# Layer 0 of a two-layer graph network: scans along partitions replaced by tiles of 128 edges that TensorE sums by rank

## The chip, the cores and the metric

The kernel runs on one core of a Trainium2 chip. The metric is the device time of one execution in microseconds; a profiled execution gives the rows shown below.

## The reference

12,500 nodes with 256 features, 200,000 edges sorted by destination, two layers, all in float32. Cut to what matters:

```python
ZU = einsum('nd,kdr->knr', x, U)                  # 4 heads x 16 = 64 numbers a node
zs, zd = ZU[:, src, :], ZU[:, dst, :]
logits = (zs * zd).sum(-1) / 4
exp_l = exp(logits - segment_max(logits, dst)[:, dst])
alpha = exp_l / (segment_sum(exp_l, dst)[:, dst] + 1e-16)
agg = segment_sum(alpha[..., None] * zs, dst)     # layer 0's aggregation
x = layernorm(x + relu(dense(x, agg, U, Dmat) - 0.05))
mean = segment_sum(x[src], dst) / degree          # layer 1's aggregation
x = layernorm(x + relu(mean @ W_l.T + b_l + x @ W_r.T))
```

## The kernel before

The five engines run programs of their own (`sync` is SP's, `gpsimd` POOL's, `tensor` PE's, `scalar` ACT's, `vector` DVE's) and meet at semaphores; each takes its instructions in the order written.

**Prologue.** PE makes zu = x U, 64 numbers for each node, which SP stores as the table `zu_rows`. POOL fetches 98 blocks of destinations (L651, `found`), DVE counts in them where each node's edges begin (L1316, L1317) and from that its rank among the nodes that have edges (`rank_of`, L1387). ACT fills the table `z_at_start` with zeros by 46 transfers (L1000), and POOL scatters zu to the place of each node's first edge (98 scatters, L676).

**Layer 0, edges.** The edges lie partition by partition, 1,564 in each, and are worked in 46 chunks of 34 columns (`edge_chunks`, L1428). For each chunk POOL gathers 34 tiles of zs, one row for each of 128 edges (`gather_zs`, L651); in every second chunk one tile comes row by row from SP (`fetch_zx`, L510) and one from ACT (L1064). SP loads the chunk of `z_at_start` (L516). DVE spreads zd along the columns by 64 scans (L1443), makes products and logits (L1452, L1454), carries the maximum by scans (L1462), and after ACT's exponential sums the weighted rows by 64 scans (L1493). ACT stores each chunk's running sums in `rows0` (L1089). Because a node's edges can lie in two partitions, the partitions' ends are then mended (L1512 to L1568).

**Layer 0, nodes.** POOL gathers each node's last row of `rows0` (98 gathers, L651), DVE normalises (L1580 to L1589), PE applies G, and the layernorm writes x1.

**Beside it.** PE and ACT make the dense part of layer 0 during the edge stage (`background_step`, L841, L851).

**Layer 1** works by tiles of 128 edges: POOL gathers rows of x1, DVE makes one-hot tiles by comparing each edge's local rank with a row 0 to 127 (L1653), PE multiplies (L951), and DVE adds each tile's sums to the window of an accumulator that begins at the tile's first rank (L1673); the ranks are read into registers by a load ahead of them (L1665). The change doesn't touch layer 1's loop.

Of the kernel before, what the change touches and what calls it, by code (L numbers as in the profile page):

```python
# [20 lines left out]
P = 128  # L21
ALU = mybir.AluOpType
ACT = mybir.ActivationFunctionType
AX_X = mybir.AxisListType.X
# [25 lines left out]
def gnn_kernel(nc, x, src, dst, U, Dmat, head_w, W_l, b_l, W_r, out):  # L50
# [14 lines left out]
    C = 34  # L65
    NCH = 46
    COLS = C * NCH
    EP = COLS * P
    ELAST = E - COLS * (P - 1)
    ROW = F + 2 * H  # L70
# [4 lines left out]
    LOOK = 2 * C  # L75
    RB = 16
    TQ = 13
# [15 lines left out]
    NZ = 4  # L93
    NX = 4
    assert FP * FQ == NF and FQ * FW <= C * F and NG * GB == NB and NG % NX == 2 and NCH % 4 == 2 and NCH % 2 == 0 and 0 < ELAST <= COLS and NF * FW == E
    assert E <= EP and D == 2 * P
# [3 lines left out]
    z_at_start = nc.dram_tensor("z_at_start", (EP + NP, F), F32, kind="Internal").ap()  # L100
    rows0 = nc.dram_tensor("rows0", (EP, ROW), F32, kind="Internal").ap()
    x1 = nc.dram_tensor("x1", (NP, D), F32, kind="Internal").ap()
    rank_rows = nc.dram_tensor("rank_rows", (P * TQ,), I32, kind="Internal").ap()
    place_rows = nc.dram_tensor("place_rows", (NP,), BF16, kind="Internal").ap()
# [6 lines left out]
    with ExitStack() as ctx:  # L111
# [13 lines left out]
        BIG = 3 * C * D  # L125
        big = sb("big", [P, BIG])
        acc = big[:, 0:KD * RANKS].rearrange("p (k r) -> p k r", k=KD)
        at = [0]

        def in_big(words):  # L130
            at[0] += words
            assert at[0] <= BIG
            return big[:, at[0] - words:at[0]]


        regA = in_big(4 * C * F)
        dst_i = regA[:, 2 * C * F:2 * C * F + COLS + 2].bitcast(I32)
        zero = regA[:, C * F:2 * C * F]
        zs = [regA[:, s * C * F:(s + 1) * C * F].rearrange("p (c f) -> p c f", f=F) for s in range(2)]
        zd = [regA[:, (2 + s) * C * F:(3 + s) * C * F].rearrange("p (c f) -> p c f", f=F) for s in range(2)]  # L140
        zu = in_big(NB * F).rearrange("p (b f) -> p b f", f=F)
        fence = regA[0:FP, 3 * C * F:3 * C * F + FQ * FW].bitcast(I32).rearrange("p (c j) -> p c j", j=FW)
        hot_lo = in_big(FQ * P // 2)[0:FP, :].bitcast(BF16).rearrange("p (c j) -> p c j", j=P)
        hot_hi = in_big(FQ * NB // 2)[0:FP, :].bitcast(BF16).rearrange("p (c j) -> p c j", j=NB)
        rows0_words = in_big(2 * C * ROW)
        row0 = [rows0_words[:, s * C * ROW:(s + 1) * C * ROW].rearrange("p (c f) -> p c f", f=ROW) for s in range(2)]

        col_i = rows0_words[:, 0:COLS].bitcast(I32)
        same, ends = (rows0_words[:, k * COLS:(k + 1) * COLS] for k in (1, 2))
        at_weights = at[0]  # L150
        Wraw = in_big(2 * KD * D).rearrange("p (w k n) -> p w k n", w=2, k=KD)
        Dm = in_big(KD * D).rearrange("p (k n) -> p k n", k=KD)
        DtD = in_big(KD * D).rearrange("p (k n) -> p k n", k=KD)

        at_node = [0]
# [6 lines left out]
        def for_group(at):  # L162
            return big[:, at:at + GB * D].rearrange("p (b f) -> p b f", f=D)
# [3 lines left out]
        normed = [for_nodes(GB * D).rearrange("p (b f) -> p b f", f=D) for s in range(2)]  # L167
        assert at_node[0] <= C * D and 4 * C * F <= C * D


        STAGED = at_node[0]
        assert STAGED <= RANKS
        yg = [for_group(C * D + u * GB * D) for u in range(NX)]
        at_third = C * D + NX * GB * D
        assert at_third <= 2 * C * D and at_third + GB * D <= at_weights - 2 * C * ROW
        assert at_weights >= 2 * C * D and at_weights + GB * D <= BIG


        HN, XG, SI, KP, LT = 4 * GB * D, 2 * GB * D, COLS + LOOK, COLS, P * TQ
# [5 lines left out]
        src_i = lower[:, at_src:at_keep].bitcast(I32)  # L185
        keep = lower[:, at_keep:at_local]
# [3 lines left out]
        xn = xg + [for_group(at_third), for_group(at_weights)]  # L190
        hg, ng1 = ([hn[:, (2 * k + s) * GB * D:(2 * k + s + 1) * GB * D].rearrange("p (b f) -> p b f", f=D)
                    for s in range(2)] for k in range(2))

        found = hn[:, 0:NB * FW].bitcast(I32).rearrange("p (b j) -> p b j", j=FW)
        ng0 = [n.rearrange("p b f -> p (b f)")[:, 0:GB * ROW].rearrange("p (b f) -> p b f", f=ROW) for n in ng1]

        at_tiles = GB * D
        dst_q = hn[:, at_tiles:at_tiles + QE + 1].bitcast(I32)
        src_q = hn[:, at_tiles + QE + 1:at_tiles + 2 * QE + 1].bitcast(I32)
        starts = hn[:, at_tiles + 2 * QE + 1:at_tiles + 3 * QE + 1]  # L200
        ranks = hn[:, at_tiles + 1:at_tiles + QE + 1]


# [10 lines left out]
        rank_row = lower[0:1, at_keep:at_keep + NT].bitcast(I32)  # L214
# [6 lines left out]
        spread = [sb(f"spread{k}", [P, GB, P]) for k in range(2)]  # L221
# [68 lines left out]
        got = scratch[:, 0:D]  # L290
# [1465 lines left out]
```

## Time and profile before

| | us |
|---|---|
| median of 3 runs | 4433.0 (4426.71 to 4439.68) |
| the profiled execution | 4432.2 |
| its span, first to last instruction | 4430.4 |
| POOL busy | 3233.0 |
| DVE busy | 2433.7 |
| PE busy | 1785.8 |
| ACT busy | 414.6 |

The span is what the trace covers; 1.8 us of the execution lie around it. Busy times add up to more than the span, since engines work beside each other, and none of them alone is the time: which engine ends last is different from stage to stage. Line numbers are those of the kernel before unless a sentence speaks of the changed one. A DVE scan stands in the program's order as SCALAR_TENSOR_TENSOR and in the trace as TENSOR_TENSOR_SCAN.

### The profile page before, as it was taken

How to read it: one execution, taken by the hardware profiler on the slowest of the kernel's cores; microseconds unless marked ns; L12 is line 12 of the kernel's file. 1: busy time of each engine (PE TensorE's matmuls, PEld its weight loads, DVE VectorE, ACT ScalarE, POOL GpSimd, SP SyncE). 2: the span in 40 equal slices, each digit the busy share in tenths (PEclk: the TensorE clock that was granted, in tenths of full speed). 3: DMA queues.
4: the chain of work that ended last, by engine and by line, in shares of the span. 5: the costliest groups of instructions: out<-in, count | busy, mean ns of one | idle time of the engine just before them, and what ended most of it. 6: DMA issues, size and time to landing. Idle time of an engine off the chain costs nothing.

```text
span 4430.4 us, 70311 instructions
## 1 busy us (share of the span) xinstructions
PE 1785.8 (40%) x9371; PEld 1504.3 (34%) x9371; DVE 2433.7 (55%) x9895; ACT 414.6 (9%) x1039; POOL 3233.0 (73%) x3450
## 2 busy tenths in 40 slices
PE   6401111211211000000086667666666666766578
PEld 5400100100100000000044556555556555665567
DVE  2206666666666666566666444544544444454458
ACT  2100100100100000000034000000000000000015
POOL 6677777777777777777665777777777777777764
PEclk7555555655655555555588787887877888788889
DMA  9903343343343332332466444444444444444448
GB/s 346 346 26 115 99 124 99 102 132 87 109 125 87 101 91 70 95 88 78 136 196 187 127 127 120 117 127 127 127 127 127 126 127 113 124 126 127 134 145 276
DMA packets 351491, 583.19 MB, mean 132 GB/s; under 512 B 107712, under 2 KB 255527, under 8 KB 333361
## 3 DMA queue, kind: packets, MB, share of 16 engines
q0 software_dynamic: 130448, 257.42, 22.2%
q1 hardware_dynamic: 159759, 182.56, 13.1%
q10 hardware_dynamic: 60818, 139.20, 8.4%
q14 instruction: 444, 3.64, 0.3%
q8 instruction: 22, 0.36, 0.0%
HBM read 412.11 MB, written 166.73 MB: 131 GB/s over the span
## 4 chain that ended last, share of the span: by engine, by line
POOL 48%; issue 22%; DMA 9%; PE 9%; ACTq 7%; DVE 3%; ACT 2%; POOLq 0%; SPq 0%; DVEq 0%
POOL sb_lower L651 24%; POOL sb_big L651 21%; ACTq L1064 6%; DMA sb_lower<-x,sb_idx_tiles 4%; PE ps_V L951 3%; POOL z_at_start L676 2%; PE ps_O L851 2%; DMA z_at_start<-sb_big 1%; DMA sb_lower<-in_x_dram 1%; ACTq L1061 1%; PE ps_V L792 1%; DMA sb_lower<-rows,sb_nidx 1%; ACT sb_lower L1038 1%; DVE sb_big L1673 1%; DMA out_dram<-sb_lower 0%
## 5 line engine op out<-in xcount | busy, mean ns | idle before, releaser
L651 POOL DMA_INDIRECT sb_big<-zu_rows,sb_idx x1520 | 1438.8, 947 | 478.9 <-issue 460.3
L651 POOL DMA_INDIRECT sb_lower<-x,sb_idx_tiles x1505 | 1423.9, 946 | 486.8 <-issue 444.9
L951 PE MATMUL ps_V<-sb_lower 128*128 128x128 f32 x6252 | 1009.3, 330 | 651.3 <-DMA sb_lower<-x,sb_idx_tiles 504.7
L951 PEld LDWEIGHTS ps_V<-sb_lower 128*128 128x128 f32 x6252 | 958.0, 241 | 715.0 <-DMA sb_lower<-x,sb_idx_tiles 553.1
L1673 DVE TENSOR_TENSOR sb_big<-ps_V,sb_big 128x256 f32 x1563 | 662.4, 424 | 850.3 <-PE ps_V L951 682.5
L841 PE MATMUL ps_T<-sb_ident,sb_lower 128*128 128x128 f32 x392 | 95.6, 334 | 1054.6 <-ACT sb_tileT L1032 602.1
L841 PEld LDWEIGHTS ps_T<-sb_ident,sb_lower 128*128 128x128 f32 x392 | 62.0, 174 | 1077.3 <-ACT sb_tileT L1032 607.7
L1493 DVE TENSOR_TENSOR_SCAN sb_big<-ps_E,sb_big 128x34 f32<-128x34 f32 x2944 | 355.3, 202 | 1.6
L1443 DVE TENSOR_TENSOR_SCAN ps_V<-ps_V,sb_big 128x34 f32<-128x34 f32 x2944 | 354.7, 208 | 0.0
L1452 DVE TENSOR_TENSOR sb_big<-ps_V,sb_big 128x2176 f32<-128x2176 f32 x46 | 111.5, 2424 | 389.5 <-DMA sb_big<-zu_rows,sb_idx 389.5
L1653 DVE TENSOR_TENSOR sb_lower<-ps_E,sb_lower 128x512 f32<-128x512 f32 x391 | 268.1, 686 | 80.6 <-issue 61.5
L882 PE MATMUL ps_T<-sb_ident,sb_scratch 128*64 128x128 f32 x4 | 1.1, 422 | 765.6 <-DVE sb_scratch L1524 765.6
L882 PEld LDWEIGHTS ps_T<-sb_ident,sb_scratch 128*64 128x64 f32 x4 | 0.5, 160 | 766.1 <-DVE sb_scratch L1524 766.0
L1032 ACT COPY sb_tileT<-ps_T 128x256 f32<-128x256 f32 x196 | 72.5, 370 | 1423.6 <-PE ps_T L841 721.7
L1477 DVE TENSOR_TENSOR sb_big<-sb_big,ps_E 128x2176 f32<-128x2176 f32 x46 | 111.4, 2421 | 135.7 <-ACT ps_E L1080 135.7
L851 PE MATMUL ps_O<-sb_M,sb_tileT 128*128 128x256 f32 x392 | 131.3, 465 | 29.6 <-ACT sb_lower L1038 27.4
L851 PE MATMUL ps_O<-sb_WT,sb_tileT 128*128 128x256 f32 x392 | 138.5, 486 | 0.0
L651 POOL DMA_INDIRECT sb_lower<-in_dst_dram,sb_frow_i x98 | 95.8, 977 | 49.3 <-issue 29.6
L676 POOL DMA_INDIRECT z_at_start<-sb_big,sb_scat_i x98 | 95.5, 975 | 33.6 <-issue 33.6
L651 POOL DMA_INDIRECT sb_lower<-rows,sb_nidx x98 | 93.2, 951 | 31.6 <-issue 26.5
L1454 DVE TENSOR_REDUCE sb_logit<-sb_big 128x136 f32<-128x2176 f32 x46 | 111.4, 2421 | 1.6
L851 PEld LDWEIGHTS ps_O<-sb_M,sb_tileT 128*128 128x128 f32 x392 | 80.0, 227 | 62.8 <-ACT sb_lower L1038 41.0
(272 smaller groups left out, 1958.9 us busy)
## 6 DMA issues: line engine op xcount, KB each, us to landing
sb_lower<-x ACTq DMA_DIRECT2D x3712, 1.0 KB
sb_lower<-x SPq DMA_DIRECT2D x3712, 1.0 KB
rows<-sb_big ACTq DMA_DIRECT2D x46, 1224.0 KB
z_at_start<-sb_big ACTq DMA_DIRECT2D x46, 1088.0 KB, 9.8
sb_big<-z_at_start SPq DMA_DIRECT2D x46, 1088.0 KB, 6.4
sb_zx<-zu_rows SPq DMA_DIRECT2D x2816, 0.2 KB
sb_zx_act<-zu_rows ACTq DMA_DIRECT2D x2816, 0.2 KB
sb_lower<-in_x_dram SPq DMA_DIRECT2D x36, 768.0 KB, 7.6
```

The costliest lines, as they stand in the source:

```text
L651: pool.indirect_dma_start(to, None, table, bass.IndirectOffsetOnAxis(ap=index.bitcast(U32), axis=0), **more).then_inc(done, 16)
L676: pool.indirect_dma_start(z_at_start, bass.IndirectOffsetOnAxis(ap=scat_i[:, b:b + 1].bitcast(U32), axis=0), zu[:, b, :], None).then_inc(z ...
L841: mm = pe.transpose(T[0][:, k * P:(k + 1) * P], xg[0][:, b, k * P:(k + 1) * P], ident[:, :])
L851: mm = pe.matmul(o, tileT[m % 2][:, k * P:(k + 1) * P], right_of[:, k, :], start=(layer == 0 and k == 0), stop=(k == KD - 1))
L951: mm = pe.matmul(tile_sums[m % 2][j][:, h, :], rows[:, h * P:(h + 1) * P], tile_hot[m % 2][:, j, :], start=True, stop=True)
L1064: act.dma_start(zx_act[p0 + k:p0 + k + 1, :].bitcast(U8), z_bytes[:, bass.ds(at_byte, 4 * F)]).then_inc(act_fetched, 16)
L1443: ins = dve.tensor_tensor_scan(zd_full[:, :, f], kp_ps, zd[s][:, :, f], 0.0, ALU.mult, ALU.add)
L1452: dve.tensor_tensor(zd[s], zd_full, zs[s], ALU.mult).then_inc(product_done, 1)
L1454: dve.tensor_reduce(logit[:, :, :].rearrange("p h c -> p c h"), zd[s].rearrange("p c (h r) -> p c h r", r=R), AX_X, ALU.add).then_inc(zd_u ...
L1493: ins = dve.tensor_tensor_scan(row0[s][:, :, f], ex[:, 0, f // R, :], zs[s][:, :, f], 0.0, ALU.mult, ALU.add)
L1653: dve.tensor_tensor(tile_hot[m % 2], iota_ps.unsqueeze(1).broadcast_to([P, BT, P]), localT[:, bass.ds(IT * i + BT * m, BT)].unsqueeze(2).b ...
L1673: dve.tensor_tensor(window, tile_sums[m % 2][j], window, ALU.add).then_inc(acc_step, 1)
```

## The change

Layer 0's edges are worked as layer 1's are: 1,563 tiles of 128 edges, in 98 batches of 16 tiles, 7 iterations of 14 batches. For each batch:

- POOL gathers 16 tiles of zs into one of 7 buffers, after DVE has finished the batch that used it 7 batches before (`gather_batch`). In batch 4 of every 7, one tile is fetched row by row by SP and one by ACT, in portions of 16 or 32 rows over several batches.
- SP loads 16 windows of a new table `zc_rows` (zu in order of rank), each beginning at a tile's first rank, the edges' local ranks spread over the partitions, and the flags that say where segments begin (`batch_tables`).
- DVE makes one-hot tiles both ways (`match_rows`, `match_ranks`); PE multiplies the windows by them, which gives zd (`spread_rows`); DVE makes products and logits; PE turns the logits so that a head and a tile are a partition (64 x 128); two scans give each segment's maximum within a tile; the maximum is carried from tile to tile in two small steps through PE (`head_of`, `of_head`); ACT makes the exponential; PE turns the weights back; DVE makes weighted rows `wz` with their weights (68 columns).
- PE sums the 16 weighted tiles of a batch by rank during the next batch (`sum_group`, 4 groups of 4 matmuls), and DVE adds them to windows of `acc0` (68 x 128), each window first scaled by `beta`, the correction of the carried maximum (`add_group`).

`z_at_start` with its fills, scatters and loads, `rows0` with its stores, the mend and the 98 gathers of last rows go. New in the prologue: the tile tables are made and stored before the edges (they were made anyway, for layer 1), and `zc_rows` is made by 28 comparisons, 98 dependent window copies and 99 transposes. In the node stage POOL copies 98 windows of `acc0` and makes the 14 one-hot groups that spread them over nodes; DVE normalises them in 4 steps for each group of 7 blocks. PE's background is cut into steps of 7 batches. Cut to the core:

```diff
-            def gather_zs(i, s):
-                pool.wait_ge(idx_ready[s], i + 1)
-                wait(pool, sums_done[s], i)
+            def gather_batch(i, m):
+                n, k = NBZ * i + m, m % ZS
+                pool.wait_ge(idx0_ready, n + 1)
+                if not isinstance(n, int) or n >= ZS:
+                    pool.wait_ge(wz_made, n - ZS + 1)
...
+                tiles = NT - (NN - 1) * BZ if is_last(i, m) else BZ - 2 if k == SP_BATCH else BZ
+                for t in range(tiles):
+                    gather(zs[k][:, t, :], zu_rows, idx0[:, m, t:t + 1], z_gathered[k])
...
+            def sum_group(i, m, g):
...
+                wait(pe, acc0_step, BZ * n + GZ * g - GZ)
...
+            BG_STEPS = ((), (0,), (1,), (2,), (3, 4), (5,), (6, 7))
+            def batch(i, m):
...
+                sums(0)
+                sums(1)
+                pe.wait_ge(logits_made, n + 1)
+                pe.transpose(lt_ps, lg[:, :], ident[:, :]).then_inc(lt_made, 1)
+                sums(2)
+                pe.wait_ge(ends_made, n + 1)
+                pe.matmul(last_ps, head_of[:, :], ends2[:, :, :], start=True, stop=True).then_inc(last_made, 1)
+                for b in BG_STEPS[m % ZS]:
+                    background_step(0, 2 * i + m // ZS, b)
+                sums(3)
+                pe.wait_ge(max_carried, n + 1)
+                pe.matmul(cp_ps, of_head[:, :], carried_max[y][:, 0:BZ], start=True, stop=True).then_inc(cp_made, 1)
...
+            def add_group(i, m, g, at_rank):
...
+                    window = acc0[:, bass.ds(at_rank[t % 8], P)]
+                    dve.scalar_tensor_tensor(out=window, in0=window, scalar=beta[y][:, t:t + 1], in1=sums0[t % 8],
+                                             op0=ALU.mult, op1=ALU.add).then_inc(acc0_step, 1)
```

DVE in the edge stage of the kernel before: one chunk of 34 columns, from the products to the last scan (`ps_E` holds the exponentials, `zs_gathered` is POOL's signal).

```order
126 L1452 TENSOR_TENSOR sb_big<-ps_V,sb_big 128x2176 [waits zs_gathered0]
127 L1454 TENSOR_REDUCE sb_logit<-sb_big 128x34x4 [waits product_done]
128 L1462 SCALAR_TENSOR_TENSOR sb_mx<-ps_V,sb_mx,sb_logit 128x34 [waits limits_made,zd_used0]
129 L1462 SCALAR_TENSOR_TENSOR sb_mx<-ps_V,sb_mx,sb_logit 128x34 x3
130 L1467 TENSOR_TENSOR ps_E<-sb_mx,ps_V 128x136 [waits max_done]
131 L1469 TENSOR_TENSOR ps_E<-sb_logit,sb_mx 128x136
132 L1472 TENSOR_TENSOR ps_E<-ps_E,sb_mx 128x136 [waits restart_added]
133 L1477 TENSOR_TENSOR sb_big<-sb_big,ps_E 128x2176 [waits exp_done]
```

These are 8 of the chunk's rows; the 64 scans that spread zd stand ahead of them, the 64 that sum the weighted rows behind.

The same place in the changed kernel, the middle of one batch on DVE: the end of a group of window adds, the carried maximum, and the step that waits for PE (`cp_made`).

```order
628 L1503 ISA [waits acc0_step]
629 L1503 SCALAR_TENSOR_TENSOR sb_big<-sb_big,sb_beta,ps_V 68x128
630 L1548 COPY sb_carried_max<-sb_carried_max 4x1 [waits max_carried]
631 L1550 COPY sb_kept<-ps_V 4x16 [waits last_made]
632 L1551 SCALAR_TENSOR_TENSOR sb_carried_max<-sb_kept,sb_carried_max,ps_V 4x16 [waits chain]
633 L1475 TENSOR_SCALAR sb_lower<-sb_lower,sb_node 128x1024 [waits zd_made,locals_loaded0]
634 L1556 TENSOR_TENSOR sb_cp_wide<-ps_V,sb_mask_t 64x16 [waits cp_made]
635 L1557 TENSOR_REDUCE sb_cp<-sb_cp_wide 64x1 [waits chain]
636 L1558 SCALAR_TENSOR_TENSOR sb_lower<-sb_lower,sb_cp 64x128 [waits chain]
637 L1560 SCALAR_TENSOR_TENSOR sb_lower<-sb_lower,sb_cp 64x1 [waits chain]
```

A few large steps on 128 partitions have become some 40 smaller ones, and DVE, which in a chunk waited for POOL and once for ACT, now waits several times in each batch for PE and for itself.

PE in the changed kernel, from the transposed logits to the carried maximum, in a batch with two background steps (L868, L878); L901 are the sums of the batch before, and in the kernel before PE had in this stage only the rows that are now L868 and L878.

```order
246 L918 MATMUL ps_V<-sb_ident,sb_lg 64x128 [waits logits_made]
247 L901 MATMUL ps_V<-sb_big 68x128 [waits acc0_step]
248 L901 MATMUL ps_V<-sb_big 68x128 x3
249 L922 MATMUL ps_V<-sb_ends,sb_head_of 4x32 [waits ends_made]
250 L868 MATMUL ps_T<-sb_ident,sb_lower 128x128 [waits bg_copied0]
251 L868 MATMUL ps_T<-sb_ident,sb_lower 128x128
252 L878 MATMUL ps_O<-sb_M,sb_tileT 128x256 [waits bg_copied0,bg_out0]
253 L878 MATMUL ps_O<-sb_M,sb_tileT 128x256
...
258 L901 MATMUL ps_V<-sb_big 68x128 [waits acc0_step]
259 L901 MATMUL ps_V<-sb_big 68x128 x3
260 L927 MATMUL ps_V<-sb_carried_max,sb_of_head 64x16 [waits max_carried]
```

The background steps and the last group of sums stand ahead of the small matmul on which DVE's row 634 waits.

## Rows read from the trace of the kernel before

**Rows 1.** The page's busy times and the chain that ended last, by line.
```profile
PE 1785.8 (40%) x9371; PEld 1504.3 (34%) x9371; DVE 2433.7 (55%) x9895; ACT 414.6 (9%) x1039; POOL 3233.0 (73%) x3450
...
POOL sb_lower L651 24%; POOL sb_big L651 21%; ACTq L1064 6%; DMA sb_lower<-x,sb_idx_tiles 4%; PE ps_V L951 3%; POOL z_at_start L676 2%; PE ps_O L851 2%; DMA z_at_start<-sb_big 1%; DMA sb_lower<-in_x_dram 1%; ACTq L1061 1%; PE ps_V L792 1%; DMA sb_lower<-rows,sb_nidx 1%; ACT sb_lower L1038 1%; DVE sb_big L1673 1%; DMA out_dram<-sb_lower 0%
```
**Rows 2.** Busy time by stretch: edge stage, layer 1 (its columns in the first line).
```profile
core 0: us, PE busy (x) PEld busy (x) DVE busy (x) ACT busy (x) POOL busy (x), PEclk, DMA share, GB/s
2000.00:2100.00 100.00, 0.00 (x0) 0.00 (x0) 69.11 (x389) 3.82 (x13) 75.60 (x81) 0.50 0.28 75
2600.00:2800.00 200.00, 130.98 (x746) 117.16 (x746) 97.83 (x223) 7.70 (x22) 151.16 (x161) 0.80 0.45 129
```
**Rows 3.** POOL's timeline (start, length, idle before and its releaser).
```profile
152.32 0.94 POOL L651 DMA_INDIRECT sb_lower<-in_dst_dram,sb_frow_i  x1 [0.30 <-issue]
168.86 0.94 POOL L651 DMA_INDIRECT sb_big<-zu_rows,sb_idx  x1 [15.59 <-DMA zu_rows<-sb_big]
200.09 0.94 POOL L651 DMA_INDIRECT sb_big<-zu_rows,sb_idx  x1 [0.30 <-issue]
216.37 1.49 POOL L676 DMA_INDIRECT z_at_start<-sb_big,sb_scat_i  x1 [1.98 <-issue]
2386.48 0.94 POOL L651 DMA_INDIRECT sb_lower<-x,sb_idx_tiles  x1 [27.91 <-DMA x<-sb_big]
```
**Rows 4.** POOL's operations by line (count, busy us, mean ns, idle before).
```profile
L651 POOL DMA_INDIRECT sb_lower<-rows,sb_nidx x98 | 93.2, 951 | 31.6 <-issue 26.5 <-DVE sb_nidx L1578 2.4 <-DMA rows<-sb_scratch,sb_end_i 2.1
L741 POOL COPY sb_tileT<-sb_big 128x256 f32 x56 | 24.6, 475 | 26.2 <-PE ps_T L974 10.6 <-DVE sb_big L1673 9.4 <-PE ps_E L974 5.4
```
**Rows 5.** DVE's operations by line and shape.
```profile
L1653 DVE TENSOR_TENSOR sb_lower<-ps_E,sb_lower 128x512 f32<-128x512 f32 x391 | 268.1, 686 | 80.6 <-issue 61.5 <-DVE sb_rank_now L1658 12.7 <-PE ps_V L951 6.5
L1454 DVE TENSOR_REDUCE sb_logit<-sb_big 128x136 f32<-128x2176 f32 x46 | 111.4, 2421 | 1.6
L1317 DVE TENSOR_REDUCE sb_fcount<-sb_scratch 128x7 f32<-128x448 f32 x14 | 8.7, 620 | 0.5
L1437 DVE SCALAR_TENSOR_TENSOR sb_big<-ps_V,sb_lower,sb_big 128x64 f32<-128x64 f32 x46 | 12.6, 275 | 0.0
L1715 DVE SCALAR_TENSOR_TENSOR sb_lower<-ps_V,sb_inv,sb_lower 128x256 f32<-128x256 f32 x70 | 30.7, 471 | 0.0
L1533 DVE TENSOR_TENSOR_SCAN sb_scratch<-sb_scratch,ps_T 64x128 f32<-64x128 f32 x1 | 0.4, 411 | 0.0
```
**Rows 6.** DVE's timeline: prologue, last scans of layer 0, window adds of layer 1.
```profile
165.87 0.62 DVE L1317 TENSOR_REDUCE sb_fcount<-sb_scratch 128x7 f32<-128x448 f32 x1
200.20 0.43 DVE L1350 TENSOR_SCALAR sb_M<-sb_M 128x512 f32<-128x512 f32 x1
215.96 1.02 DVE L1404 CAST sb_lower<-sb_lower 128x1664 f32<-128x1664 int32 x1
2213.59 7.71 DVE L1493 TENSOR_TENSOR_SCAN sb_big<-ps_E,sb_big 128x34 f32<-128x34 f32 x64
2706.55 2.08 DVE L1673 TENSOR_TENSOR sb_big<-ps_V,sb_big 128x256 f32 x4
2708.99 0.69 DVE L1653 TENSOR_TENSOR sb_lower<-ps_E,sb_lower 128x512 f32<-128x512 f32 x1 [0.36 <-issue]
```
**Rows 7.** PE's timeline: background steps at 621 us, sums in layer 1.
```profile
621.39 0.69 PE L841 MATMUL ps_T<-sb_ident,sb_lower 128*128 128x128 f32 x2 [41.95 <-ACT sb_tileT L1032]
621.87 1.92 PE L851 MATMUL ps_O<-sb_M,sb_tileT 128*128 128x256 f32 x4
628.87 0.38 PE L841 MATMUL ps_T<-sb_ident,sb_lower 128*128 128x128 f32 x2
629.60 1.13 PE L851 MATMUL ps_O<-sb_M,sb_tileT 128*128 128x256 f32 x4 [0.35 <-ACT sb_lower L1038]
2704.28 2.02 PE L951 MATMUL ps_V<-sb_lower 128*128 128x128 f32 x16 [1.96 <-DVE sb_lower L1653]
```
**Rows 8.** SP's queue: one tile fetched row by row.
```profile
590.00 52.58 SPq L510 DMA_DIRECT2D sb_zx<-zu_rows  x128
```

More of the change, by code:

```diff
@@ new lines, in spread_places, with ranks_of @@
+            def spread_places(c):
+                pool.wait_ge(places_loaded[c % 2], 16 * (c // 2 + 1))
+                pool.tensor_scalar(spread[c % 2][:, :, :], places[c % 2][:, :, :], node[:, 0:1], None, ALU.is_equal
+                                   ).then_inc(spread_made, 1)
+            def ranks_of(layer, g):
+                at_rank = [pool.alloc_register(f"rank{layer}_{g}_{k}") for k in range(GB + 1)]
+                pool.load(at_rank, rank_of_i[0:1, g, :])
+                return [pool.snap(r, donate=True, min_val=0, max_val=N) for r in at_rank]
@@ L734, in _ @@
             for g in range(NG):
-                at_rank = [pool.alloc_register(f"rank{g}_{k}") for k in range(GB + 1)]
-                pool.load(at_rank, rank_of_i[0:1, g, :])
-                at_rank = [pool.snap(r, donate=True, min_val=0, max_val=N) for r in at_rank]
+                at_rank = ranks_of(1, g)
                 for q in range(NQ):
@@ L910, in dense @@
                     mm.then_inc(n_made[0], 1)
-            def warm_up(n):
-                pe.wait_ge(bg_out[0], GB * NG)
-                pe.wait_ge(mend_dma, 32)
-                for k in range(n):
-                    pe.matmul(O[0], M[:, 0, 0:P], M[:, :, :].rearrange("p k n -> p (k n)"), start=True, stop=True)
-            warm_up(18)
+                    if not (isinstance(t, int) and g == NG - 1):
+                        turn_windows(g + 1, q)
+            for q in range(NQ):
+                turn_windows(0, q)
             node_groups_of(pe, dense)
@@ L1121, in std @@
+            act.wait_ge(rows_scaled, 4)
+            act.wait_ge(zu_stored, 16 * NG)
+            stage_rows0(0)
+            fetch_rows0(0, 0)
+            iterations(act, lambda i: [batch(i, m) for m in range(NBZ)])
             def std(layer, g, s):
@@ new lines, in _ @@
+            dve.wait_ge(ranks_loaded, 16)
+            for half in range(2):
+                match_rows(0, 0, half)
+            match_ranks(0, 0)
+            dve.wait_ge(acc0_cleared, 1)
+            products(0, 0, 0)
+            iterations(dve, lambda i: [batch(i, m) for m in range(NBZ)])
+            for g in range(4):
+                if g % 2 == 0:
+                    at_rank = at_ranks(rank_now0[0:1, BZ * (NBZ - 1) + 4 * g:BZ * (NBZ - 1) + 4 * g + 8], 8)
+                add_group(NIZ - 1, NBZ - 1, g, at_rank)
```

1172 lines of the change are left out of this document (582 added, 590 removed).

## The prediction

> **What bounds the kernel now.** I read the page's busy times first, then the chain that ended last, then each stage's stretch. POOL is the busiest engine, and the chain is led by its gathers: 24% of the span in layer 1's, 21% in layer 0's [rows 1]. In the edge stage of layer 0 100 us hold 81 gathers, so 1.25 us each, of which 0.95 are shown busy and 0.30 as issue: POOL never rests, while DVE is busy for 69 us and PE for none [rows 2]. Every DVE product waits for gathers, none of them for DVE. Layer 1's stretch has nearly the same pace, 161 instructions in 200 us, with PE busy for 131 at a granted clock of 0.80 [rows 2]. Layer 0's milestones are: the last block of destinations fetched at 153.3 us, the first gather of zs at 168.86, the last scan ended at 2213.59 + 7.71 = 2221.3, and layer 1's first gather at 2386.48 [rows 3, 6]. The change leaves layer 1's loop as it is, so it is worth what it does to that last number.
>
> **The change, part by part.**
>
> *POOL.* It loses 98 scatters and 98 gathers of last rows, at 1.25 us each 123 us a piece [rows 4], and gets 15 more gathers of zs (1,535 for 1,520). A batch has 1535/98 = 15.66 gathers: 15.66 x 1.25 = 19.6 us. It can start at 153.5, as soon as the destinations are fetched, and fill seven buffers, 110 gathers, by 291. Then it needs DVE's release of batch 0.
>
> *When DVE can start its batches.* Counting ends at 166.5 [rows 6], ranks follow about 5 us later, at 171. Then come 14 rounds that make `zc_rows`: two comparisons of 128x512 and 128x384 (0.69 and 0.55 by the 128x512 row, 0.61 and 0.47 when run one behind the other), a rank load of 0.36 and seven dependent copies at about 0.40, their 0.27 for 128 columns and 0.13 between dependent steps, as below, with a handoff of 0.4: some 4.7 a round, 65 in all, to 236. 99 transposes in 13 groups at an estimated 2.6 a group (eight at 0.19, a copy and two handoffs) take 34, to 270; the last store, the ranks, 16 loads on SP at 0.41 (52.58/128) [rows 8], their landing and the first spread 23 more. Start: 293, with 20 either way.
>
> *One batch on DVE.* Fixed cost about 0.155 us and 1.04 ns a column, from 620 ns for 448 columns and 2,421 for 2,176 [rows 5].
> - Products: 2 x 128x512 from PSUM at 0.69 [rows 5]: 1.37.
> - Reduction of 1,024 columns: 1.22, between the two rows named.
> - 16 window adds of 68x128. Layer 1's are 128x256 and four take 2.08, so with 0.424 for one the pitch is 0.55, 0.13 over the operation [rows 6]. The scaled form takes 0.275 for 64 columns and 0.471 for 256 [rows 5], so 0.34 for 128; pitch 0.47, four in 1.75, sixteen in 7.0. Two loads of ranks at 0.36, the gap ahead of the comparison in layer 1 [rows 6]: 7.7 in all.
> - Two scans of 64x128 at 0.41, the second overlapped [rows 5]: 0.76.
> - `match_rows`, 2 x 1,024 columns: unseen in this form. Nearest is a scalar operation of 128x512 within SBUF in 0.43 [rows 6], at half the rate's cost: 0.69 each; at full rate 1.22. I take the first, 1.4, as it is the same kind: one tensor, SBUF to SBUF; the other end adds 1.05.
> - `match_ranks`, 2,048 columns: 0.69 + 1,536 x 1.04 ns = 2.3.
> - The weighted rows, 1,024 columns: 1.22.
> - 14 small operations at 0.2 to 0.3, six waiting for the one before: 2.7.
>
> Sum 18.7. That is just under POOL's 19.6, and DVE has nothing to spare: 98 batches mean that 1 us a batch is 98 us.
>
> *What of PE's work DVE waits for.* Four results are wanted in a batch. Three have cover: while PE turns logits DVE adds four windows, and while ACT and PE turn the weights DVE has eight adds, `match_rows`, a product and `match_ranks`, some 8 us. The fourth, the carried maximum, has little. The last four sums may not begin before the second group of window adds has ended, and DVE then has only the two small steps and one `match_rows`, 1.15 us. In that time PE must finish its background steps, four sums and a small matmul, with three handoffs of about 0.35, the wait shown ahead of a background matmul [rows 7].
> - PE at 2.4 GHz: a background step repeats every 1.7 (0.38 + 1.13 and a wait) and a group of adds covers one; two of seven batches have two steps and lose 1.55, 0.44 a batch. Sums 0.5 (four of 16 in 2.02) + matmul 0.3 + handoffs 1.05 - 1.15 = 0.7. Together 1.15.
> - PE at 1.2 GHz: a step costs 0.69 + 1.92 = 2.6; four batches lose 0.75, two lose 3.35, 1.4 a batch; the rest 1.3, as sums and matmul take about 0.6 longer. Together 2.7, and with a us for handoffs that are no longer covered 3.7.
>
> The bounds are 0, if everything overlaps, and 3.7. Layer 1 mixes matmuls and waits as this stage will, at a granted 0.80 [rows 2], which is 0.6 of the time at the upper level: 0.6 x 1.15 + 0.4 x 2.7 = 1.8. I take 1.8; a batch is 20.5, so DVE with PE, and no longer POOL, sets the pace.
>
> *Other queues.* SP issues 21 table transfers a batch at 0.4 and 128 rows in 7 batches at 0.41: 17 us a batch, 22 to 24 in the batches with 32 rows, where it runs behind by a few us against a lead of about 10. ACT's rows take 13 us after its exponential and end before it is next asked. I cost both at nothing; without that lead the window loads would be late by 3 us in three of seven batches, 1.3 on the mean. The zero fill and 46 stores hid beside other work, so nothing is gained there beyond the 15.6 us that POOL waited for `zu_rows` [rows 3], which are spent before DVE can start.
>
> *Nodes.* Before, 165 us from the last scan to layer 1's first gather, of which 98 gathers and about 14 of mending. Now POOL has 98 copies of under 0.48 [rows 4] and 14 one-hot groups, about 80, and no longer leads. DVE has four chains of three small steps a group, 2.6 for 1.5 before, on top of its own sums and statistics: about 10.5 a group, 147, with 28 at the end [rows 3] and the first group 5: 180, so 15 more.
>
> *Sum.* 293 + 98 x 20.5 = 2302; the last batch's window adds 10, so 2312; nodes 180: layer 1 starts at 2492, 105 later than 2386.5. On the profiled execution's 4432.2 that is 4537; the median of the runs is 0.8 higher: **4538**.
>
> **Rivals.**
> 1. *The waits for PE are covered, and DVE alone sets the pace.* Then a batch is 18.7, and 98 x 1.8 = 176 less: 4362, faster. For it: the background matmuls that began at 621.87 took 1.92, those at 629.60 1.13 [rows 7], so PE does not need a full queue to come to the upper level; the removed 196 POOL operations and the mend are real. Against it: the sums behind the second group of adds. It decides from 20.5 - 105/98 = 19.4 us a batch down. POOL cannot stop it: seven buffers full at 291, 91 batches at 19.6 from the release at 313 end at 2093, before DVE's 2126.
> 2. *PE stays at 1.2 GHz.* In the edge stage the granted clock was 0.50 with PE idle [rows 2], and no row shows it with short bursts and waits on DVE. Then 18.7 + 3.7 = 22.4 a batch: 186 more, 4724.
> 3. *DVE holds up POOL's gathers.* The scatter at 216.37 took 1.49, a gather 0.94, where the cast of 215.96 to 216.98 was already running; the gather of 200.09, begun before a scalar operation at 200.20, took its 0.94, and the operation its 0.43 [rows 3, 6]. `match_rows` is of that kind, twice 0.69 a batch: at most 1.4 more, 21.0 a batch for POOL; 313 + 91 x 21.0 + 20 = 2244, nodes 180: 38 later, 4471 even if DVE waits for nothing. With a half of that the batch is 20.3, 64 us less, 4407. The Trainium skill, "SBUF — State Buffer", section "Who interferes with whom", says that DVE in such a mode and GpSimd take one pair of ports in turn, whoever issues first for the whole instruction; by that rule the scatter's delay agrees, but the unhurt operation at 200.20 doesn't show the other half.
> 4. *Nothing moves*: gains of POOL and losses of DVE cancel, at 19.3 to 19.5 a batch.
>
> **Numbers.** A measurement of this kernel tells about 0.3%, 13 us, from no change. The forecast (19.6 to 21.5 a batch, 4450 to 4636) gets 0.41, the slow PE (above that) 0.15, the covered waits 0.34, a hold-up of POOL 0.06 (half of it slower, a third faster), an exact cancelling 0.04. Faster 0.36, same 0.06, slower 0.58. The likeliest case's own range is 4450 to 4636. For 8 in 10 the range must reach to both the first and the second rival: **4350 to 4725**.
>
> **What would show it.** Right: POOL's gathers of zs start near 153 and from about 290 on pause once a batch, their releaser DVE's weighted rows; DVE is busy over 85% in the edge stage; its largest wait is at the first step after the carried maximum (L1556), released by PE L927; DVE's batches begin near 293 and repeat every 20 to 21 us; layer 1 starts near 2490. Wrong: gathers without pauses at 1.25, or DVE waiting at the products for gathers (the first rival or the third); a granted clock of 0.5 to 0.6 in this stage (the second); waits of PE for `zc_rows` windows, which would mean that SP's queue leads.

## The result: 5.3% slower, and SP's queue, not DVE with PE, sets the pace

The changed kernel takes 4669.0 us (median of 3, 4668.28 to 4671.1) against 4433.0: ratio 1.0533, 95% interval 1.0508 to 1.0558. Forecast were 4538 and slower; the sign was right, but 236 us were lost where 105 were forecast. The profiled execution takes 4671.1 us, with a span of 4669.3.

The page's busy times and the start of the chain that ended last, of the changed kernel:

```profile
PE 3086.6 (66%) x16875; PEld 2694.2 (58%) x16875; DVE 2797.4 (60%) x6997; ACT 443.8 (10%) x1018; POOL 3160.4 (68%) x3375
...
SPq 26%; POOL 26%; issue 21%; PE 11%; DVE 8%; DMA 5%; DVEq 1%; ACT 1%; POOLq 0%; ACTq 0%
```

A quarter of the chain is SP's queue, which had 0% of the chain of before:

```profile
POOL 48%; issue 22%; DMA 9%; PE 9%; ACTq 7%; DVE 3%; ACT 2%; POOLq 0%; SPq 0%; DVEq 0%
```

Milestones of the changed kernel, from POOL's and DVE's timelines (start, length, idle before): first gather of zs, first and last reduction of a batch, the last window adds, layer 1's first gather.

```profile
156.26 0.94 POOL L660 DMA_INDIRECT sb_big<-zu_rows,sb_idx  x1 [0.31 <-issue]
275.50 1.22 DVE L1534 TENSOR_REDUCE sb_lg<-sb_lower 128x64 f32<-128x1024 f32 x1
2426.89 1.22 DVE L1534 TENSOR_REDUCE sb_lg<-sb_lower 128x64 f32<-128x1024 f32 x1
2452.53 1.77 DVE L1503 SCALAR_TENSOR_TENSOR sb_big<-sb_big,sb_beta,ps_V 68x128 f32 x4 [0.20 <-DVE sb_big L1503]
2626.42 1.04 POOL L660 DMA_INDIRECT sb_lower<-x,sb_idx_tiles  x1 [31.67 <-DMA x<-sb_lower]
```

Layer 1 starts at 2626.4 in place of 2386.5 [rows 3], 240 later, and takes as long as before (4669.3 - 2626.4 = 2042.9, before 2043.9), so all of it was lost ahead of layer 1. A batch takes (2426.89 - 275.50)/97 = 22.18 us, forecast 20.5. What DVE waits for there, in total us, times and longest, from 270 to 2,420 us:

```profile
DVE sb_lower L1475 <- DMA sb_big<-local_rows: 154.3, 24, 11.6
DVE sb_lower L1475 <- DMA sb_lower<-local_rows: 146.2, 34, 11.3
DVE sb_big L1503 <- issue: 62.5, 100, 1.5
DVE sb_cp_wide L1556 <- PE ps_V L927: 45.1, 45, 2.3
```

300 us of waits, 3.1 a batch, are for the spread local ranks (`local_rows`), which SP issues behind the 16 windows; the wait for PE that the forecast was about (L1556) is 45 us, 0.46 a batch. (The `issue` line is DVE reading ranks into registers ahead of the window adds, some 0.6 us once a batch; the forecast has two such loads at 0.36 in its batch.) SP's queue shows why the ranks are late (start, length, operations):

```profile
1810.34 12.45 SPq L517 DMA_DIRECT2D sb_big<-zu_rows  x32
1824.24 10.52 SPq L530 DMA_DIRECT2D sb_lower<-zc_rows  x16
1834.97 0.35 SPq L531 DMA_DIRECT2D sb_big<-local_rows  x1
1835.51 1.72 SPq L535 DMA_DIRECT2D sb_lower<-flag_rows  x4
1838.34 12.36 SPq L517 DMA_DIRECT2D sb_big<-zu_rows  x32
...
1856.20 8.10 SPq L530 DMA_DIRECT2D sb_lower<-zc_rows  x16
1864.51 0.33 SPq L531 DMA_DIRECT2D sb_lower<-local_rows  x1
```

From the windows at 1824.24 to those at 1856.20 are 32 us, for one batch's tables, 32 rows and a background load. DVE's operation that needs the ranks issued at 1864.51 begins at 1868.61, after 8.54 us of idling, of which 4.1 lie behind the issue:

```profile
1859.85 0.23 DVE L1551 TENSOR_TENSOR_SCAN sb_carried_max<-sb_kept,sb_carried_max,ps_V 4x16 f32<-4x16 f32 x1
1868.61 0.76 DVE L1475 TENSOR_SCALAR sb_lower<-sb_lower,sb_node 128x1024 f32<-128x1024 bf16 x1 [8.54 <-DMA sb_lower<-local_rows]
```

By place among 7 batches the mean is 20.7, 28.8, 26.5, 19.1, 19.8, 19.0 and 21.4 us: the second and third follow portions of 32 rows. In the whole edge stage SP waits for DVE only 105 us of 2,150.

### The profile page after: what moved, and what is told of

Read it like the earlier page. It is cut to its first block, busy times and chain, and to the rows that moved or that the text cites. A ratio compares the mean times of both kernels' runs of the same rounds, so it can differ in the third digit from the quotient of the medians.

```text
span 4669.3 us, 89295 instructions
## 1 busy us (share of the span) xinstructions
PE 3086.6 (66%) x16875; PEld 2694.2 (58%) x16875; DVE 2797.4 (60%) x6997; ACT 443.8 (10%) x1018; POOL 3160.4 (68%) x3375
## 3 DMA queue, kind: packets, MB, share of 16 engines
q0 software_dynamic: 124496, 250.97, 20.5%
q1 hardware_dynamic: 417263, 247.36, 18.8%
## 4 chain that ended last, share of the span: by engine, by line
SPq 26%; POOL 26%; issue 21%; PE 11%; DVE 8%; DMA 5%; DVEq 1%; ACT 1%; POOLq 0%; ACTq 0%
POOL sb_lower L660 26%; SPq L530 10%; SPq L517 9%; PE ps_V L901 3%; DMA sb_lower<-x,sb_idx_tiles 3%; PE ps_V L1009 2%; DVE sb_big L1503 2%; SPq L514 2%; SPq L535 2%; SPq L525 2%; PE ps_O L878 1%; DVE sb_big L1574 1%; DMA sb_lower<-local_rows 1%; SPq L531 1%; ACT sb_lower L1155 1%
## 5 line engine op out<-in xcount | busy, mean ns | idle before, releaser
L1009 PEld LDWEIGHTS ps_V<-sb_lower 128*128 128x128 f32 x6252 | 950.2, 239 | 716.8 <-DMA sb_lower<-x,sb_idx_tiles 571.4
L890 PE MATMUL ps_V<-sb_lower 128*128 128x64 f32 x3136 | 612.3, 377 | 448.4 <-DVE sb_lower L1475 278.1
L890 PEld LDWEIGHTS ps_V<-sb_lower 128*128 128x128 f32 x3136 | 582.7, 287 | 460.8 <-issue 459.4
L901 PE MATMUL ps_V<-sb_big 128*68 128x128 f32 x3136 | 612.1, 369 | 251.4 <-DVEq L1579 190.4
L901 PEld LDWEIGHTS ps_V<-sb_big 128*68 128x68 f32 x3136 | 537.0, 201 | 323.5 <-issue 319.9
L1503 DVE SCALAR_TENSOR_TENSOR sb_big<-sb_big,sb_beta,ps_V 68x128 f32 x1568 | 537.0, 342 | 238.3 <-issue 64.5
L1480 DVE TENSOR_TENSOR sb_big<-ps_E,sb_lower 128x2048 f32<-128x2048 f32 x98 | 223.4, 2280 | 0.8 <-issue 0.8
L1475 DVE TENSOR_SCALAR sb_lower<-sb_lower,sb_node 128x1024 f32<-128x1024 bf16 x98 | 75.1, 767 | 182.0 <-DMA sb_lower<-local_rows 182.0
L1494 DVE TENSOR_TENSOR sb_lower<-ps_V,sb_big 128x512 f32<-128x512 f32 x196 | 134.3, 685 | 24.4 <-issue 15.6
L878 PE MATMUL ps_O<-sb_WT,sb_tileT 128*128 128x256 f32 x392 | 138.4, 486 | 0.0
L868 PE MATMUL ps_T<-sb_ident,sb_lower 128*128 128x128 f32 x392 | 91.8, 321 | 57.1 <-DMA sb_lower<-in_x_dram 35.3
L1534 DVE TENSOR_REDUCE sb_lg<-sb_lower 128x64 f32<-128x1024 f32 x98 | 119.7, 1221 | 3.3
L1574 DVE TENSOR_TENSOR sb_big<-sb_big,ps_V 128x1024 f32<-128x1024 f32 x98 | 118.2, 1206 | 0.0
```

Of the source, the lines that this page charges most:

```text
L878: mm = pe.matmul(o, tileT[m % 2][:, k * P:(k + 1) * P], right_of[:, k, :], start=(layer == 0 and k == 0), stop=(k == KD - 1))
L890: mm = pe.matmul(zd_ps[:, t - HZ * half, :], ot[:, t, :], zw[y][:, t, :], start=True, stop=True)
L901: mm = pe.matmul(sums0[t % 8], wz[:, t, :], hot0[y][:, t, :], start=True, stop=True)
L1009: mm = pe.matmul(tile_sums[m % 2][j][:, h, :], rows[:, h * P:(h + 1) * P], tile_hot[m % 2][:, j, :], start=True, stop=True)
L1480: dve.tensor_tensor(hot0[y], iota_ps.unsqueeze(1).broadcast_to([P, BZ, P]), localT[:, bass.ds(BZ * n, BZ)].unsqueeze(2).broadcast_to([P, B ...
L1503: dve.scalar_tensor_tensor(out=window, in0=window, scalar=beta[y][:, t:t + 1], in1=sums0[t % 8], op0=ALU.mult, op1=ALU.add).then_inc(acc0_ ...
```

## Experiments

Each run's own kernel of before is the base of its ratio. "A batch" is the distance from the first to the last reduction of a batch, divided by 97. A round is 7 batches.

| run | us | a batch, us |
|---|---|---|
| changed kernel | 4669.0 | 22.18 |
| short_windows | 4651.1 | 21.96 |
| no_act_rows | 4667.0 | 22.13 |
| sp_rows_spread | 4600.6 | 21.27 |
| sp_spread_flags_by_act | 4454.7 | 19.71 |
| sp_half_rows | 4441.7 | 19.81 |
| pool_fetches_sp_tile | 4412.7 | 19.48 |
| sums_late | 4407.2 | 19.52 |
| rows_shared | 4384.8 | 19.29 |
| fewer_gathers | 4387.5 | 19.31 |
| fewer_gathers_bg_late | 4420.4 | 19.66 |
| fewer_gathers_sums_late | 4330.5 | 18.77 |
| no_match_rows | 4354.3 | 18.88 |

**pool_fetches_sp_tile.** SP's rows are taken away; POOL gathers that tile. From here on it is called the run without SP rows.

```diff
-                    if j < len(PORTIONS):
-                        fetch_rows(0, zs[SP_BATCH][:, BZ - 1, :], zu_rows, F, zrow_fetched, *PORTIONS[j])
...
-                tiles = NT - (NN - 1) * BZ if is_last(i, m) else BZ - 2 if k == SP_BATCH else BZ
+                tiles = NT - (NN - 1) * BZ if is_last(i, m) else BZ - 1 if k == SP_BATCH else BZ
```

> The changed kernel, but SP fetches no rows in layer 0: POOL gathers that tile with the other 15 (ACT still fetches its one). Theory A (SP's queue sets the pace: in the trace of the changed kernel DVE waits 289 us at L1475 for the spread local ranks that SP issues late, and a round of 7 batches takes 155 us): SP loses 128 rows at 0.39 us and their register loads, some 8 us a batch, DVE's waits at L1475 go, and a batch falls from 22.2 to DVE's own 19.0 to 19.4; 98 x 2.9 = 280 us less, so 4370 to 4420. Theory B (the forecast: DVE with its waits for PE sets the pace): a batch stays at 21 or more, 4600 to 4670. Theory C (POOL's gathers would be next): 15.8 gathers at 1.25 us, 19.8 a batch, but with seven buffers of lead POOL does not bind before the last batch, so C differs from A only if the gathers get slower.

Measured: 4412.65 us, 0.9931 of before (0.9908 to 0.9954), 19.5 a batch. The waits for ranks are gone, and SP waits for DVE 601 us from 300 to 2,160. What DVE still waits for, from 300 to 2,080 us:

```profile
DVE sb_cp_wide L1547 <- PE ps_V L919: 72.6, 86, 2.2
DVE sb_big L1494 <- issue: 54.3, 95, 0.7
DVE sb_idx L1572 <- DVE sb_beta L1569: 17.8, 72, 0.3
```

So SP's rows alone turn a kernel that is 0.7% faster than before into one that is 5.3% slower. Theory B falls.

**short_windows.** Each window load brings a quarter of its rows.

```diff
-                    sp.dma_start(zw[y][:, t, :], zc_rows[bass.ds(at_rank[t], P), :]).then_inc(zw_loaded[y], 16)
+                    sp.dma_start(zw[y][0:32, t, :], zc_rows[bass.ds(at_rank[t], 32), :]).then_inc(zw_loaded[y], 16)
```

> The changed kernel, but each of SP's 16 window loads of a batch brings 32 of its 128 rows, so 8 KB and 32 packets in place of 32 KB and 128; the rest of zd's rows is left out of the computation. The number of SP's instructions is the same. If SP's issue time sets the pace: a batch stays at 21.5 to 22.2 (4600 to 4670) unless the issue of one load gets shorter with its rows, which its pitch (0.51 to 0.66 us for a window, 0.39 for a single row) will show. If the DMA engines' work on small packets is what is late: landing is earlier, a batch falls to 19.5 to 20, some 4400 to 4450.

Measured: 4651.11, one run, 21.96 a batch. A quarter of the windows' bytes and packets changes next to nothing: it is not the DMA engines' work on the windows that is late. The load of the ranks itself was left as it is.

**no_act_rows.** POOL gathers ACT's tile.

```diff
-                if j < 3:
-                    fetch_rows0(k, 32 * (j + 1))
```

> The changed kernel, but ACT fetches no rows in layer 0 and POOL gathers that tile; SP's rows stay. If SP's queue sets the pace, POOL has 2 us a batch to spare and the time stays within 0.5% of the changed kernel, 4650 to 4690. If POOL's gathers or the rows that ACT fetches late matter, it moves: POOL's 1.25 us more in 7 batches would be 17 us in all, slower; ACT's exponential coming sooner would be faster by what DVE waits for it, now next to nothing.

Measured: 4667.03, one run: within 0.1% of the changed kernel. While SP sets the pace, ACT's tile is worth nothing.

**sp_rows_spread.** The same rows on SP, in other batches: 16, 16, 16, 16, 32, 0 and 32 behind the tables of the seven.

```diff
-            PORTIONS = ((0, 32), (32, 32), (64, 32), (96, 16), (112, 16))
+            PORTIONS = ((32, 16), (48, 16), (64, 16), (80, 16), (96, 32))
...
+                        fetch_rows(0, zs[SP_BATCH][:, BZ - 1, :], zu_rows, F, zrow_fetched, 0, 32)
```

> The changed kernel with the same SP instructions, but SP's 128 rows lie 32, 16, 16, 16, 16, 32 over six of seven batches in place of 32, 32, 32, 16, 16 over five. If SP's queue as a whole is full (its waits for DVE are 105 us of 2,150 in the edge stage, so 147 of 155 us a round are its own): a batch falls to 21.0 to 21.5 at best, 4550 to 4620. If only the crowded batches are late (28.8 and 26.5 us in the second and third of seven, 19 to 21 in the others): 19.5 to 20, some 4400 to 4450. If DVE and PE set the pace: no change.

Measured: 4600.57, 1.0355 of before (1.0319 to 1.0392), 21.27 a batch: the queue as a whole is full. SP's waits from 300 to 2,080 us, and batches with 16 rows, with 32 and with none:

```profile
SPq L530 <- DVE sb_lower L1566: 23.9, 12, 2.4
```
```profile
1822.92 8.46 SPq L530 DMA_DIRECT2D sb_lower<-zc_rows  x16
...
1841.71 8.53 SPq L530 DMA_DIRECT2D sb_lower<-zc_rows  x16
...
1867.69 8.49 SPq L530 DMA_DIRECT2D sb_lower<-zc_rows  x16
1876.39 0.35 SPq L531 DMA_DIRECT2D sb_big<-local_rows  x1
1876.92 1.72 SPq L535 DMA_DIRECT2D sb_lower<-flag_rows  x4
1878.80 0.57 SPq L507 DMA_DIRECT2D sb_stage<-sb_row_bytes  x1
1882.67 8.12 SPq L530 DMA_DIRECT2D sb_lower<-zc_rows  x16
```

18.8, 26.0 and 15.0 us. Of the 15.0 without rows 2.1 are one of the 12 waits for DVE, from the end of the register load at 1880.40 to 1882.52. The other 12.9 are SP's own: windows 8.5, or 0.53 each where I had 0.4, ranks, flags and row indices 2.6, and the rest reading registers and gaps. By pitch from one instruction to the next a round is 148 us: windows 61.5, rows 44, the register loads ahead of the windows 11.5 (1.4 each, and SP's few waits) and of the rows 8.5 (1.07 for 16), flags 14, other transfers and loops 8.

**sp_half_rows.** From the second round on SP fetches 64 rows.

```diff
+            FEWER = ((0, 16), (16, 16), (32, 16), (48, 16), (0, 0))
```

> The changed kernel, but from the second round of 7 batches on SP fetches 64 of its 128 rows (four portions of 16); the other 64 keep the rows of an earlier round, so part of one tile in 112 is not computed from its own edges. Theory A (SP's queue, worked out from the run with spread rows: 148 us a round, of which rows 53): SP needs 148 - 26 = 122 us a round, 17.4 a batch, and its fullest batches about 19.5, so DVE's waits at L1475 all but vanish and a batch is 19.3 to 19.6, 4390 to 4420, as without any SP rows. If the cost were linear in the rows without a threshold: half way between 4413 and 4669, some 4540.

Measured: 4441.74, one run, above the 4390 to 4420 expected, because the first round keeps all rows and takes 158.7 us in place of some 137. After it a batch takes 19.6. There is a threshold, as theory A has it: half the rows bring all but the first round back.

**sp_spread_flags_by_act.** The spread rows, and ACT issues the flags.

```diff
-                for h in range(H):
-                    sp.dma_start(fl[y][h * BZ:(h + 1) * BZ].rearrange("t k e -> t (k e)"), flag_rows[bass.ds(n * BZ, BZ), :]
+                if not isinstance(n, int) or n + 2 < NN:
+                    load_flags(n + 2, m % 2)
```

> The run with SP's rows spread over six batches, and ACT instead of SP issues the four flag loads of a batch, behind its exponential; nothing is left out. Theory A: SP needs 148 - 14 = 134 us a round, 19.1 a batch, just under DVE's 19.3; waits at L1475 fall from 225 us to under 50 and a batch to 19.3 to 19.8, so 4390 to 4430. With two of 112 tiles not gathered by POOL it can beat the run without SP rows by at most 18 us. If something other than SP's issue time makes the tables late: a batch stays near 21.

Measured: 4454.66, 1.0019 (1.0002 to 1.0036). A batch takes 19.71, as expected, and 14 us a round off SP's queue gave 146 us against the run with spread rows. The same transfers were made, by another issuer, so it is SP's issuing that is late. The time is 25 us above what I expected, of which 15 are that this kernel fetches 32 rows ahead of the first batch, which starts at 290 in place of 275. The waits for ranks fell from 225 us to 67, not under 50.

**fewer_gathers**, **fewer_gathers_bg_late**, **fewer_gathers_sums_late.** These measure the forecast's own term, DVE with its waits for PE, with POOL and SP out of the way: SP fetches no rows, and from the second round on POOL gathers 12 of a batch's 16 tiles. The second run also moves the background steps on PE, the third the last sums:

```diff
+                if not (isinstance(i, int) and i == 0) and not is_last(i, m):
+                    tiles = 12
```
```diff
-                for b in BG_STEPS[m % ZS]:
-                    background_step(0, 2 * i + m // ZS, b)
                 sums(3)
...
+                for b in BG_STEPS[m % ZS]:
+                    background_step(0, 2 * i + m // ZS, b)
```
```diff
-                sums(3)
                 pe.wait_ge(max_carried, n + 1)
                 pe.matmul(cp_ps, of_head[:, :], carried_max[y][:, 0:BZ], start=True, stop=True).then_inc(cp_made, 1)
+                sums(3)
```

> The run without SP rows, and from the second round on POOL gathers 12 of a batch's 16 tiles (the rest keep the rows of an earlier round, so a quarter of zs is not the edges' own). It measures the forecast's term alone, DVE with its waits for PE, with neither POOL (12 x 1.29 = 15.5 us a batch) nor SP (13.5) near it. The forecast: 18.7 of DVE and 1.8 of waits for PE, 20.5 a batch. The run without SP rows had 0.8 us of waits for PE: then 19.0 to 19.3 a batch. If POOL's late gathers were what held that run at 19.5, this one is faster by up to 0.5 a batch, 50 us.

> The run with 12 gathers a batch, and PE takes its background steps behind the carried maximum and the first spread instead of ahead of the last sums; nothing else is moved. If the waits at the step after the carried maximum come from the background steps that stand ahead of it: they fall from 0.8 us a batch to 0.4, the batches with two steps lose their 2 us, 30 to 50 us in all. If they come from the window adds that the last sums wait for: no change.

> The run with 12 gathers a batch (a quarter of zs keeps the rows of an earlier round), and the last four sums behind the carried maximum. With POOL out of the way: a batch falls from 19.3 to 18.6 to 18.8, 4320 to 4340, if the sums are what DVE waited for; if it is the handoff to PE itself, 19.1 to 19.3 and 4370 to 4390.

Measured: 19.31, 19.66 and 18.77 us a batch (one run each). The step that waits for the carried maximum, in the first and the third run, from 300 to 2,080 us:

```profile
DVE sb_cp_wide L1553 <- PE ps_V L921: 72.1, 83, 2.3
```
```profile
DVE sb_cp_wide L1553 <- PE ps_V L920: 20.7, 26, 1.3
```

With the background moved the wait stays (66 us) and others come, so it did not cause it; with the sums moved it falls from 0.78 to 0.22 a batch. The last sums, which wait for the second group of window adds, are most of what DVE waited for: moving them took 0.54 us off a batch, and the whole wait was 0.78, where the forecast had 1.8.

**sums_late.** The same move of the sums in the run without SP rows.

> The run without SP rows, and PE makes the carried maximum's small matmul before the last four sums of the batch before, not behind them; nothing is left out. If the wait at the step after the carried maximum (0.8 us a batch in that run) comes from the sums, which may not begin before the second group of window adds has ended: it falls to 0.2 or less, and DVE's floor from 19.3 to 18.7. But POOL had no pause there, 1,549 gathers at 1.288 us from 156 to 2,149 us, so the time may fall by no more than 10 to 20 us, 4395 to 4410. If POOL is not what holds that run, by 50 us, 4360.

Measured: 4407.2, 0.9939 (0.9918 to 0.9961), the same as without the move. DVE's floor fell, and the wait moved to the gathers:

```profile
DVE sb_lower L1485 <- DMA sb_big<-zu_rows,sb_idx: 68.1, 36, 3.0
...
DVE sb_cp_wide L1547 <- PE ps_V L918: 16.3, 26, 1.0
```

**no_match_rows.** What slows POOL's gathers in the run without SP rows. DVE makes the one-hot tiles that spread zd for the first batch only.

```diff
+                if isinstance(n, int) and n == 0:
...
+                else:
+                    dve.sem_inc(ot_made, 1)
```

> The run without SP rows, and DVE makes the one-hot tiles that spread zd only for the first batch (2 x 128x1024 a batch are left out; zd of the later batches is spread by the first batch's ranks). In that run a gather takes 1.288 us from one to the next instead of the 1.249 of the kernel before, and 102 of the 129 gathers that began during this operation took some 0.4 us longer, 40 us in all. If the operation holds up the gathers (third rival): their pitch falls to 1.255 to 1.265 and the last gather of zs comes at 2,100 to 2,115 instead of 2,149; time 4360 to 4385. If the slower gathers come of something else (the DMA engines' packets, SP's transfers): the pitch stays at 1.28 to 1.29, and the time at 4400 to 4415, since POOL had no pause.

Measured: 4354.26, one run. The pitch of the gathers falls to 1.250, the value of before, and the last comes at 2,091.5, both a little below what was expected, as is the time. DVE's own batch is shorter here too, so the pitch, not the time, is the evidence. In the run without SP rows, a gather and the `match_rows` (L1467) that runs when it begins, and a gather in this run:

```profile
1805.25 1.26 POOL L652 DMA_INDIRECT sb_big<-zu_rows,sb_idx  x1 [0.30 <-issue]
```
```profile
1804.94 0.75 DVE L1467 TENSOR_SCALAR sb_lower<-sb_lower,sb_node 128x1024 f32<-128x1024 bf16 x1
```
```profile
1806.45 0.94 POOL L652 DMA_INDIRECT sb_big<-zu_rows,sb_idx  x1 [0.30 <-issue]
```

**rows_shared.** Nothing is left out: SP takes 80 rows, ACT 176, in portions of 16 and 32, and the last sums stand behind the carried maximum.

```diff
-            PORTIONS = ((0, 32), (32, 32), (64, 32), (96, 16), (112, 16))
+            PORTIONS = ((0, 16), (16, 16), (32, 16), (48, 16), (64, 16))
...
+                elif j == 3:
+                    fetch_rows2(k, 112, 16)
...
+                        fetch_rows2(k + 1, 80, 32)
```

> The changed kernel with the last four sums behind the carried maximum, and its two row-by-row tiles shared anew: SP takes 80 rows in portions of 16, ACT 176; POOL gathers 1,535 tiles; nothing is left out. Theory A: SP needs 148 - 17 - 3 = 128 us a round, 18.3 a batch, less than DVE's 18.7; POOL has 14 gathers less than in the run without SP rows, 18 us. So 4380 to 4400, faster than both kernels. If SP still runs late in the five batches with rows (12.7 of tables, 6.5 of rows, 3.3 of background in one): waits at L1475 of 50 to 150 us and 4410 to 4450.

Measured: 4384.81, 0.9891 of before (0.9868 to 0.9914): faster than both kernels. DVE waits for the spread ranks 29 us from 300 to 2,140 (17.4 and 11.9 in the two buffers), POOL gathers from 156 to 2,129 without a pause, and that is what now bounds the edge stage.

## Why the prediction had the sign by luck and the size wrong

- **The sign: luck.** The forecast was slower because of DVE's waits for PE, and gave 19.4 us a batch as the point from which the change is faster. That mechanism alone takes 19.31, and the run without SP rows is 0.7% faster than before. The change is slower by a term that the forecast put at nothing.
- **SP's queue: the step that failed.** "17 us a batch, 22 to 24 in the batches with 32 rows, ... I cost both at nothing." The kind of the danger was named and priced at 1.3 a batch without its lead, but the term was mis-sized: SP needs 148/7 = 21.1 us a batch (2 us a round of waits included), not 17, and 26 with 32 rows. The terms given, 21 x 0.4 and 128 x 0.41 / 7, make only 15.9. I took the pitch of a row fetch, 0.41, for a window load, which takes 0.55 with its address, and counted no register loads ahead of the windows (1.4 a batch). Against a DVE batch of 19.3 that is no lead that runs short now and then, but a full queue. It also should have been a rival of its own: a queue at 17 of 20 on the mean and above in three of seven deserved a time. In runs: 22.18 with SP's rows, 19.48 without.
- **The start and the nodes.** Batches began at 275 (forecast 293, within the 20 given), and from the last window adds, 2454.3, to layer 1 were 172 us (forecast 180). Together 25 us better than forecast.
- **DVE's own batch: right.** Forecast 18.7; with POOL and SP out of the way 19.31 less 0.78 of waits for PE is 18.5.
- **The wait for PE: right place, mis-sized.** It is where I put it, at the step after the carried maximum, and the last sums cause most of it, as the third experiment of that group shows. But it is 0.8, not 1.8. I weighed the two clock levels by layer 1's mean. In the trace of the run without SP rows PE is at the lower level (granted 0.50) behind its longest pauses, in sums for which DVE waits 2.5 us in all (300 to 2,080 us), and at the upper one (1.00) by the time the carried maximum comes:

```profile
1818.20 3.65 PE L893 MATMUL ps_V<-sb_big 128*68 128x128 f32 x16 [1.77 <-DVEq L1570]
...
1825.30 1.04 PE L893 MATMUL ps_V<-sb_big 128*68 128x128 f32 x8
1826.27 0.28 PE L919 MATMUL ps_V<-sb_carried_max,sb_of_head 4*64 4x16 f32 x2
```

  These are 0.228 us a matmul in the first row and 0.130 in the second. The granted clock (PEclk) of the two stretches:

```profile
core 0: us, PE busy (x) PEld busy (x) DVE busy (x) ACT busy (x) POOL busy (x), PEclk, DMA share, GB/s
1813.00:1822.00 9.00, 7.23 (x33) 6.68 (x33) 7.91 (x14) 0.00 (x0) 6.64 (x8) 0.50 0.44 118
1824.00:1830.00 6.00, 4.81 (x38) 4.16 (x37) 4.17 (x16) 1.47 (x4) 4.48 (x6) 1.00 0.15 33
```

  The background steps ahead of it, which I charged 0.44 to 1.4 a batch, cost nothing that moving them gave back (one run, 33 us slower).
- **POOL.** Forecast 1.25 a gather; 1.288 with DVE's `match_rows` beside it (third rival, which allowed 1.4 us a batch; it is 0.6). In the changed kernel that costs nothing, since POOL pauses for DVE. Once SP is relieved it decides: the first rival's 4362 was missed by 50 us in the run without SP rows, whose last gather comes at 2,149 where that rival had 2,093.
- **Sum.** Layer 1 starts 134 us later than forecast: 1.68 us more in each of 97 batches, 163, less the 25 of start and nodes and 3 at the last batch and its window adds.

Of what I said would show it right, three signs failed: DVE was busy for 70% of the edge stage and not over 85%, its largest wait was not at L1556, and a batch took 22.2 us. Of what would show it wrong, one sign came: waits that mean "that SP's queue leads", though DVE's for the local ranks, which stand behind the windows in the queue, and not PE's for the windows.

## What to carry to other kernels

Add up each DMA queue by the pitch of its own rows, one price for each kind of transfer, with the register loads and address arithmetic that stand between them, and set it against the pace of the engine that it feeds: a queue that is estimated at 17 of 20, with three batches in seven above that, can be the bound if one price is off, as it was here. Before costing a queue at nothing, look at its fullest stretch and at what stands last in it. Where two engines feed off one, share work out to the queue with time left: 48 rows moved from SP to ACT, in smaller portions, and the order of PE's last sums were worth 6% here (1.0533 and 0.9891 of before).

## What the runs showed of the hardware

- A load of 16 words into SP's registers takes 1.07 us ahead of row fetches and 1.4 ahead of the windows; a window load with its address from a register 0.55, a row 0.35 without the register load. The size of the transfer hardly counts: 8 KB in place of 32 KB made a batch 0.2 us shorter (one run).
- One DVE operation of 0.74 us, `match_rows`, twice a batch, and POOL's gathers hold each other up. In the run without SP rows, from 300 to 2,080 us, 82 of the 108 gathers that began during it took on the mean 0.34 us longer, and 62 of the 139 that were under way when it began took 0.36 us longer. Together that is 53 of the 56 us by which the 1,381 gathers exceed 0.944 each; without the operation the pitch is 1.250 again. The Trainium skill, "SBUF — State Buffer", section "Who interferes with whom", has DVE in a mode that uses two ports and GpSimd exclude each other, whoever issues first holding the ports for the whole instruction. The gathers that began second agree. By the recorded starts not all of the others do: a gather that began at 1809.31, before the operation at 1809.57, still took 1.12. And 13 operations that began 0.49 to 0.58 us into a gather took 0.88 to 0.97 us themselves, while that gather took its 0.94; 6 others in the same stretch took 0.74 at most and their gather 1.33 to 1.43. No pair was held on both sides. One of the 13:

```profile
444.55 0.94 POOL L652 DMA_INDIRECT sb_big<-zu_rows,sb_idx  x1 [0.30 <-issue]
```
```profile
445.09 0.92 DVE L1467 TENSOR_SCALAR sb_lower<-sb_lower,sb_node 128x1024 f32<-128x1024 bf16 x1
```

  If the rule holds, a gather takes the ports later than its recorded start; when it does so, no run shows.
- TensorE's granted clock changes within a batch of 19 us: in the run without SP rows 90 of the 92 batches between 300 and 2,100 us have both levels, 0.50 behind PE's pauses and 1.00 in the middle. The mean is 0.66 in the changed kernel (300 to 2,400 us) and 0.72 in rows_shared (300 to 2,100).
